# An audio tower kernel: the first and last pipeline turns written out in orders of their own

## What was changed

Each engine's call of `pipeline` over all 22 turns is replaced by a written list of steps for the first turns, `pipeline` over the middle ones (turn 6 to 16 or so), and a written list for the last ones. The step functions, the turn and the work stay as they are, and so do the banks and buffers; only the order on each engine, and which readers `freed` names, differ in the two lists. The start on PE, ACT, DVE and POOL, and the end on PE, ACT and DVE:

```diff
 @block.tensor
-            pipeline(pe, turn, range(BATCH + 6))
+            convolve(seq[0], 0, head=True)
+            convolve(seq[0], 1)
+            convolve(seq[0], 2)
+            convolve(seq[1], 0, ("z", seq[0]), head=True)
+            convolve(seq[1], 1, ("f", seq[0]))
+            turn_h(seq[0])
+            convolve(seq[1], 2, ("o", seq[0]))
+            convolve(seq[2], 0, ("z", seq[1]), head=True)
+            convolve(seq[2], 1, ("f", seq[1]))
+            turn_x(seq[0])
+            project(seq[0], "k", ("o", seq[1]), head=True)
+            project(seq[0], "q")
+            convolve(seq[3], 0, ("z", seq[2]), head=True)
+            convolve(seq[2], 2, ("k", seq[0]))
+            value_project(seq[0], ("f", seq[2]))
...
+            score(seq[0], 0, 2)
+            turn_x(seq[1], ("xb", seq[0]))
+            score(seq[0], 2, 0, ("s1", seq[0]), first=True)
...
+            pipeline(pe, turn, range(6, 18))
...
+            turn_x2(seq[14], ("up3", seq[13]))
+            turn_band(seq[15], 0, ("ot", seq[14]), head=True)
+            turn_band(seq[15], 2, ("dn", seq[13]))
+            turn_band(seq[15], 1, ("op", seq[14]))
+            up(seq[14], 3, ("x2b", seq[14]), head=True)
+            attend(seq[15], 0, ("tb0", seq[15]), head=True)
...
 @block.scalar
-            pipeline(act, turn, range(BATCH + 6))
+            tanh_z(seq[0])
+            tanh_f(seq[0])
+            half_forget(seq[0])
+            tanh_o(seq[0])
+            tanh_z(seq[1])
+            tanh_f(seq[1])
+            half_forget(seq[1])
+            norm1_ln(seq[0])
+            norm1_exp(seq[0])
+            tanh_o(seq[1])
+            norm1_rows(seq[0])
+            norm1_back(seq[0])
+            tanh_z(seq[2])
+            tanh_f(seq[2])
+            copy_k(seq[0])
+            copy_q(seq[0])
...
+            pipeline(act, turn, range(5, 17))
...
 @block.vector
-            pipeline(dve, turn, range(BATCH + 6))
+            recur_in(seq[0])
+            recur(seq[0])
+            recur_out(seq[0])
+            stats1(seq[0])
+            recur_in(seq[1])
+            recur(seq[1])
+            shift_rows(seq[0])
+            recur_out(seq[1])
+            recur_in(seq[2])
+            recur(seq[2])
+            products(seq[0], 0, 1, head=True)
...
+            pipeline(dve, turn, range(6, 17))
...
+            softmax_sum(seq[13])
+            softmax_rcp(seq[13])
+            score_add(seq[14], 1)
...
+            finish(seq[13])
+            attention_sum(seq[15])
+            attention_norm(seq[15])
+            route_max(seq[14])
...
 @block.gpsimd
-            pipeline(pool, turn, range(BATCH + 6))
+            local_products(seq[0], 3, head=True)
+            local_products(seq[0], 1)
+            local_products(seq[0], 2)
+            far_products(seq[0], 0)
+            far_products(seq[0], 1)
+            local_products(seq[1], 3, head=True)
...
+            pipeline(pool, turn, range(6, 17))
...
```

More of the change, by code:

```diff
@@ L346, in turn @@
                     store_out(a6)
-            pipeline(sp, turn, range(BATCH + 6))
+            load_x(seq[2])
+            load_x(seq[3])
+            write_values(seq[0])
+            load_x(seq[4])
+            read_near(seq[0])
+            read_far(seq[0])
+            write_attn(seq[0])
+            read_values(seq[0])
+            read_band(seq[0])
+            write_values(seq[1])
+            read_near(seq[1])
+            pipeline(sp, turn, range(5, 17))
+            read_far(seq[13])
+            write_attn(seq[13])
+            read_values(seq[13])
+            write_values(seq[14])
+            read_band(seq[13])
+            read_near(seq[14])
+            read_far(seq[14])
+            write_attn(seq[14])
+            read_values(seq[14])
+            read_band(seq[14])
+            write_values(seq[15])
+            read_near(seq[15])
+            read_far(seq[15])
+            store_out(seq[11])
+            write_attn(seq[15])
+            read_values(seq[15])
+            read_band(seq[15])
+            store_out(seq[12])
+            store_out(seq[13])
+            store_out(seq[14])
+            store_out(seq[15])
             sp.wait_ge(out_stored[0], 32 * BATCH // 2)
@@ new lines, in _ @@
+            project(seq[0], "k", ("o", seq[1]), head=True)
[3 more added lines that the diff above has]
+            value_project(seq[0], ("f", seq[2]))
+            convolve(seq[3], 1, ("v", seq[0]))
+            turn_h(seq[1], ("ht", seq[0]))
+            project(seq[0], "g")
+            score(seq[0], 1, 0, ("g", seq[0]), first=True)
+            score(seq[0], 1, 1)
+            score(seq[0], 1, 3)
@@ new lines, in _ @@
+            score(seq[0], 1, 2, last=True)
+            score(seq[0], 0, 1, ("z", seq[3]), first=True)
+            score(seq[0], 0, 0)
+            score(seq[0], 0, 2)
+            turn_x(seq[1], ("xb", seq[0]))
+            score(seq[0], 2, 0, ("s1", seq[0]), first=True)
+            score(seq[0], 0, 3, last=True)
+            score(seq[0], 2, 1, last=True)
+            turn_scores(seq[0], 1, ("q", seq[0]))
+            turn_scores(seq[0], 0, ("s0", seq[0]))
+            project(seq[1], "k", ("o", seq[2]), head=True)
@@ new lines, in _ @@
+            project(seq[1], "q", ("ts1", seq[0]))
+            turn_scores(seq[0], 2, ("s2", seq[0]))
+            value_project(seq[1], ("f", seq[3]))
+            convolve(seq[3], 2, ("k", seq[1]))
+            convolve(seq[4], 0, ("ts0", seq[0]), head=True)
+            project(seq[1], "g", ("ts2", seq[0]))
+            turn_h(seq[2], ("ht", seq[1]))
+            convolve(seq[4], 1, ("v", seq[1]))
+            score(seq[1], 1, 0, ("g", seq[1]), first=True)
+            score(seq[1], 1, 1)
+            score(seq[1], 1, 3)
@@ new lines, in _ @@
+            score(seq[1], 1, 2, last=True)
+            score(seq[1], 0, 1, ("z", seq[4]), first=True)
+            score(seq[1], 0, 0)
+            score(seq[1], 0, 2)
+            score(seq[1], 2, 0, ("s1", seq[1]), first=True)
+            score(seq[1], 0, 3, last=True)
+            score(seq[1], 2, 1, last=True)
+            turn_scores(seq[1], 1, ("q", seq[1]))
+            turn_x(seq[2], ("xb", seq[1]))
+            turn_scores(seq[1], 0, ("s0", seq[1]))
+            turn_scores(seq[1], 2, ("s2", seq[1]))
@@ new lines, in _ @@
+            turn_band(seq[0], 0, ("f", seq[4]), head=True)
+            turn_band(seq[0], 2)
+            project(seq[2], "k", ("o", seq[3]), head=True)
+            project(seq[2], "q", ("ts1", seq[1]))
+            turn_band(seq[0], 1, ("xb", seq[2]))
+            attend(seq[0], 0, ("tb0", seq[0]), head=True)
+            attend(seq[0], 2)
+            attend(seq[0], 1)
+            convolve(seq[4], 2, ("k", seq[2]))
+            turn_o(seq[0], ("pv", seq[0]))
+            convolve(seq[5], 0, ("ts0", seq[1]), head=True)
@@ new lines, in _ @@
+            out_project(seq[0], ("tb1", seq[0]))
+            value_project(seq[2], ("ot", seq[0]))
+            project(seq[2], "g", ("ts2", seq[1]))
+            convolve(seq[5], 1, ("v", seq[2]))
+            turn_h(seq[3], ("ht", seq[2]))
+            score(seq[2], 1, 0, ("g", seq[2]), first=True)
+            score(seq[2], 1, 1)
+            score(seq[2], 1, 3)
+            score(seq[2], 1, 2, last=True)
+            score(seq[2], 0, 1, ("z", seq[5]), first=True)
+            score(seq[2], 0, 0)
@@ new lines, in _ @@
+            score(seq[2], 0, 2)
+            pipeline(pe, turn, range(6, 18))
+            score(seq[14], 2, 0, ("s1", seq[14]), first=True)
+            score(seq[14], 0, 3, last=True)
+            score(seq[14], 2, 1, last=True)
+            turn_x(seq[15], ("op", seq[12]))
+            turn_band(seq[13], 0, ("v", seq[14]), head=True)
+            turn_scores(seq[14], 1, ("q", seq[14]))
+            turn_scores(seq[14], 0, ("s0", seq[14]))
+            turn_scores(seq[14], 2, ("s2", seq[14]))
@@ new lines, in _ @@
+            up(seq[12], 2, ("k", seq[15]))
+            turn_o(seq[13], ("pv", seq[13]))
+            up(seq[12], 1, ("ts2", seq[14]))
+            out_project(seq[13], ("up0", seq[12]))
+            value_project(seq[15], ("ot", seq[13]))
+            project(seq[15], "g", ("up1", seq[12]))
+            positions(seq[12], ("up2", seq[12]))
+            down(seq[12], 0, ("lg", seq[12]), head=True)
+            down(seq[12], 1)
+            down(seq[12], 2)
+            score(seq[15], 1, 0, ("g", seq[15]), first=True)
@@ new lines, in _ @@
+            score(seq[15], 1, 1)
+            score(seq[15], 1, 3)
+            score(seq[15], 1, 2, last=True)
+            score(seq[15], 0, 1, ("up3", seq[12]), first=True)
+            score(seq[15], 0, 0)
+            score(seq[15], 0, 2)
+            score(seq[15], 2, 0, ("s1", seq[15]), first=True)
+            score(seq[15], 0, 3, last=True)
+            score(seq[15], 2, 1, last=True)
+            turn_scores(seq[15], 1, ("q", seq[15]))
+            turn_scores(seq[15], 0, ("s0", seq[15]))
@@ new lines, in _ @@
+            positions(seq[14], ("up2", seq[14]))
```

(377 more changed lines are left out.)

43 lines of the change are left out of this document (added).

## The program it belongs to

```python
# 1. quasi-recurrent tokenizer: convolution of width 2, then a scan over 374 rows
z = tanh(conv(W_z, b_z)); f = sigmoid(conv(W_f, b_f)); o = sigmoid(conv(W_o, b_o))
c = f_t * c + (1 - f_t) * z_t;  h_t = o_t * c
# 2. sparse attention on layernorm(h): 8 heads of 16, offsets 0..32 and 48, 64, 96, 128, 192, 256
scores[o] = q . (k shifted by o) * (1 + scale_embed[o]) / 4 + bias[o, head]
out = softmax over offsets, times v shifted by o; h += (out * if_gain * sigmoid(gate)) @ W_out + b_out
# 3. routed feed-forward on layernorm(h): 64 experts with ONE shared FFN, top 2, capacity 128
probs = softmax(x @ router_w.T); keep = position of the token within its expert < 128
h += (sum of kept top-2 probs) * (gelu(x @ w1.T + b1) @ w2.T + b2)
```

## Where the time went without the edit

| what | value |
|---|---|
| time, median of 3 | 443.13 us (442.23 to 443.18) |
| the profiled execution | 445.57 us, its span 443.8 us |
| busy: PE, DVE, ACT, POOL | 416.6 us (94%), 384.3 (87%), 324.2 (73%), 372.8 (84%) |
| mean granted TensorE clock | 0.977 of full speed |
| chain that ended last, by engine | PE 71%, DVE 6%, POOL 6%, issue 4% |
| table loads of ACT | 40, 51.3 us |
| DMA | 56.08 MB, 126 GB/s |

### Profiler output for the unedited kernel

The page is one execution under the profiler, slowest core; times in us unless marked ns, Lnnn a source line. Parts: engine busy times, 40 slices in busy tenths (PEclk is TensorE's granted clock), DMA queues, the critical chain, the costliest instruction groups (busy, mean ns, idle before and its releaser), DMA issues.

```text
span 443.8 us, 12681 instructions
## 1 busy us (share of the span) xinstructions
PE 416.6 (94%) x4554; PEld 284.5 (64%) x4554; DVE 384.3 (87%) x873; ACT 324.2 (73%) x728; POOL 372.8 (84%) x389
## 2 busy tenths in 40 slices
PE   8768888999999999999999999999999999998884
PEld 5333545576767767676767767676767675757663
DVE  2247899999999999999999999999999999997562
ACT  3355776968788696868788797868788787867773
POOL 7529799999998989899898989899898999995611
PEclk9869999999999999999999999999999999999888
DMA  8303366372644627272644627272734546465200
GB/s 288 120 0 102 83 193 167 111 192 62 151 136 119 177 65 199 78 193 67 155 128 114 180 73 209 63 192 68 171 110 114 162 108 169 108 169 133 93 18 17
DMA packets 78702, 56.08 MB, mean 126 GB/s; under 512 B 28304, under 2 KB 71344, under 8 KB 78512
## 3 DMA queue, kind: packets, MB, share of 16 engines
q1 hardware_dynamic: 78640, 55.28, 45.9%
HBM read 35.56 MB, written 19.70 MB: 125 GB/s over the span
## 4 chain that ended last, share of the span: by engine, by line
PE 71%; DVE 6%; POOL 6%; issue 4%; ACT 2%; POOLq 0%; DVEq 0%; ACTq 0%
PE bank L417 18%; PE bank L506 8%; PE bank L483 8%; PE bank L393 5%; PE bank L367 5%; PE bank L445 5%; PE bank L368 4%; PE bank L433 4%; PE bank L425 3%; POOL fprod L1173 2%; DVE prod L886 2%; PE bank L475 2%; POOL prod L1188 2%; PE bank L401 2%; PE bank L385 2%
## 5 line engine op out<-in xcount | busy, mean ns | idle before, releaser
L1188 POOL TENSOR_TENSOR prod<-q,k 128x1496 f32<-128x1496 f32 x48 | 144.5, 3027 | 29.1 <-ACT k L653 15.8
L886 DVE SCALAR_TENSOR_TENSOR prod<-bank,par,k 128x1496 f32<-128x1496 f32 x80 | 141.0, 1765 | 5.1 <-ACT q L647 5.1
L417 PE MATMUL bank<-prod,ew 128*32 128x374 f32 x1024 | 87.7, 479 | 2.9 <-POOL prod L1188 1.8
L1173 POOL TENSOR_TENSOR fprod<-q,k 128x374 f32<-128x374 f32 (+6 forms) x112 | 80.1, 749 | 0.0
L417 PEld LDWEIGHTS bank<-prod,ew 128*32 128x32 f32 x1024 | 31.2, 109 | 47.7 <-issue 38.6
L754 ACT ACTIVATE hid<-bank,par 128x374 f32<-128x374 f32 x64 | 36.7, 574 | 27.2 <-PE bank L483 25.1
L587 ACT ACT_TABLE_LOAD x40 | 51.3, 1283 | 1.5 <-PEq L1322 0.7
L483 PE MATMUL bank<-x,par 128*128 128x374 f32 x128 | 49.3, 496 | 0.7 <-ACT x L707 0.7
L506 PE MATMUL bank<-par,hid 128*128 128x128 f32 x384 | 47.9, 276 | 0.3 <-ACT hid L754 0.3
L506 PEld LDWEIGHTS bank<-par,hid 128*128 128x128 f32 x384 | 45.9, 192 | 2.9 <-issue 0.4
L367 PE MATMUL bank<-xT,par 128*128 128x374 f32 x96 | 42.8, 529 | 2.7 <-DMA xT<-x_dram 2.6
(11 more groups left out here) (119 smaller groups left out, 877.7 us busy)
## 6 DMA issues: line engine op xcount, KB each, us to landing
band<-band_scratch SPq DMA_DIRECT2D x16, 768.0 KB, 4.9
band_scratch<-attn SPq DMA_DIRECT2D x64, 180.4 KB, 3.0
vnear<-v_scratch SPq DMA_DIRECT2D x48, 192.0 KB, 2.9
v<-v_scratch SPq DMA_DIRECT2D x32, 192.0 KB, 4.1
v_scratch<-vtok SPq DMA_DIRECT2D x16, 192.0 KB, 2.8
xT<-x_dram SPq DMA_DIRECT2D x16, 187.5 KB, 3.3
vfar<-v_scratch SPq DMA_DIRECT2D x16, 128.0 KB, 3.3
out_dram<-osb SPq DMA_DIRECT2D x16, 128.0 KB
```

Of the source, the lines that this page charges most:

```text
L417: done = mm(home(f"s{c}")[32 * g:32 * g + 32, lo:N], ew[:, c * CW + j, :], src[:, j, lo:N], start=first or only, stop=last or only)
L886: v.scalar_tensor_tensor(bass.AP(prod[c][:, :, :].tensor, part * N, [[CW * N, 128], [PARTS * N, w], [1, N]]), home("q")[:, 0:N].unsqueeze( ...
L1173: last = g.tensor_tensor(fprod[:, i, o:N], q[q_.s][:, o:N], k[q_.s][:, KPAD:KPAD + N - o], ALU.mult)
L1188: g.tensor_tensor(bass.AP(prod[c][:, :, :].tensor, part * N, [[CW * N, 128], [PARTS * N, w], [1, N]]), q[q_.s][:, :].unsqueeze(1).broadcas ...
```

## Expected

The prediction took the middle to be bound by TensorE, busy for 25.00 of 25 us, and left unchanged. Its sum was 443.1 - 8 (fill) - 3 (drain) = 432.1 us, predicted as 432 us, range 426 to 438 us.

## On the chip

Faster: a run takes 1.6% less time than it did.

The new kernel takes 435.64 us (434.97 to 436.61) and the old one 443.15 us (442.07 to 444.24), six runs each: a ratio of 0.9836, with an interval of 0.9813 to 0.9858, or 7.5 us less. The profiled execution of the new kernel took 434.99 us, with a span of 433.2 us. So about 3 us of the 10.6 belong to the two executions and not to the change. The two launches also begin differently: GpSimd's first setup step on the parameters starts at 10.14 us in the old trace and at 9.50 in the new one, before any changed order acts, and the third input lands at 16.85 and 16.52 us.

What follows compares the result with a forecast made beforehand.

Steps and rivals of the forecast that it cites:

- Carried to the end: All later turns: whatever the fill wins should last to the end, because they start that much earlier.
- The fill's size: First turns: first products at about 23.5 us, 7 us earlier; with 1 us around the second sequence, 8 us.
- One more microsecond from sequences 1 to 5: Fill: reordered steps around the second sequence may give 1 us more, making 8 us.
- Three microseconds from the drain: Last turns: mostly one sequence's chain of small steps that no order shortens; the new order was given 3 us.
- 8 + 3: The predicted gains in us: 8 from the fill and 3 from the drain, taken from 443.1 us.
- The feared other side: Second to fourth or last two sequences: a step held back eats the 8 us, drain grows 3: 446 us; slower 0.03.

## Afterwards

### Why the prediction was right, and where its sum was off

The forecast was 432 us (426 to 438), faster; 435.64 us was measured, 7.5 us less than the 443.15 of the old kernel.

**The main cause is the way of the first sequence to its q and k.** The turns of the middle are bound by TensorE (PE), busy for 25.00 of 25 us, and all start as much earlier as that way is done earlier. In the old order sequence 0 has its h at 11.94 us, but PE turns it to rows only at 21.16 us, behind the convolutions of sequence 2, whose input lands at 16.85 us. In the new one this turn runs at 12.57 us, the layernorm steps run during the wait for that input and during its convolutions, and GpSimd starts its first products at 22.57 and not at 30.52 us. A kernel with the old order of steps in which only sequence 0's layernorm and copies were moved, and PE was kept busy with matmuls on zeros in its wait for that input, took 436.15 us against 443.60 of the old kernel beside it (0.9831), about as much less as the whole change (0.9836). The equal times are in part a coincidence, as that kernel has the old drain, and a clock held up by matmuls that the new kernel lacks. That the other moved steps of the fill give little stands on the traces: the products of sequence 10 start at 254.7 us in that kernel and at 254.5 in the new one.

**Carried to the end: right.** The forecast said that what the fill wins lasts. The first products of sequences 10 and 15 start 8.0 and 8.1 us earlier, after a lead of 7.95 us at sequence 0; 0.33 us of it is no work of the change, since the third input landed that much earlier in the new trace. With the layernorm alone moved the lead was 4.64 us at the first sequence and 4.64 at the last.

**The fill's size: about right, but its cause was told by half.** The forecast gave the whole fill 8 us; the timed runs give it 5.5 to 6.5. It put the first products at 23.5 us, and they start at 22.57, or 6.05 us after the third input lands, where the old trace has 13.67. It named the clock without giving it a term, yet had it in the sum unsaid: its 19.3 us for the end of sequence 2's convolutions takes them at full clock, while they took 4.31 us in the old trace and 2.62 in the new one. The old order with matmuls on zeros in PE's waits, where the granted clock was then 1.00 and not 0.72 and 0.62, takes 10.28 us from landing to products, and the kernel 440.67 us against 443.22. So 3.4 of the 7.6 us between the old and the new trace are what the old trace lost to a clock of 1.2 GHz, and the other 4.2 are order.

The 3.4 us are two things. One half, 1.7 us, is the stretch around PE's wait of 3.69 us for the layernorm: in both traces of the old fill the clock fell within that wait, and the new order, which has no such wait, takes the loss away with it. The other half is the stretch after the wait of 2.20 to 2.45 us for the third input. This wait stands in the new order too. The clock fell after it in two of the six traces that have it, in the old kernel's and in the one with the layernorm alone moved, and not in the other old fill, which took 11.97 us, nor in the three of the new one. So nothing shows that the new order prevents this fall, and 1.7 us of the 7.6 may be the luck of two executions: without them 5.9 us are left, which lies between the 5.5 and 6.5 of the timed runs. The Trainium skill, "TensorE: Matmul & The Clock Gate", Part 1, says that this clock gate has two levels and goes by how busy the array has lately been; by that rule, the traces agree as far as the longer wait goes (idle PE was followed by the lower level, and filling the idle time kept the higher one), and after the shorter wait the level fell in some executions only.

With the layernorm alone moved, and one stretch of the lower clock left, the kernel took 438.31 us against 443.22 and 8.33 us from landing to products. The last 2.3 us to the new fill's 6.05 are 1.5 of clock and 0.8 of ScalarE's order (the xn copy behind another sequence's tanh).

**One more microsecond from sequences 1 to 5: too much.** The forecast gave the reordered steps around the second sequence 1 us. In the new trace sequence 1's products do start 8.6 us early and not 7.95, but at sequence 4 the lead is 8.0 again. From sequence 0 to sequence 15 the lead grows by 0.10, 0.18 and 0.35 us in the three traces with the new fill, and changes by at most 0.04 in the four others without it, so these steps gave 0.1 to 0.35 us. What took back the rest between sequences 2 and 4 stays open.

**Three microseconds from the drain: mis-sized.** The new drain alone took 442.19 us against 443.22 (0.9976, interval 0.9961 to 0.9992), so 1.0 us. The profiles show only 0.2 to 0.3 us as order: from the first to the last start of the last four outputs it is 38.4 us in the two traces of the new order and 38.6 to 38.7 in the three of the old one in which the clock stays up. In the other three of the old order the clock fell once or twice in the drain, and it took 39.8, 41.5 and 41.0 us. The rest of the 1.0 us could thus be runs of the old drain in which the clock fell, or chance within the interval. The granted clocks lean to the first: their mean is 0.989 over ten runs with the new drain alone (0.984 to 0.992) and 0.987 over 26 of the old kernel (0.981 to 0.994). But these ranges overlap, and whether the new order makes such stretches rarer stays open. The forecast's own sentence, that the drain is one sequence's chain which no order shortens much, held; the 3 us beside it didn't follow from it. The output of sequence 13 still ends right before the last band is turned (407.5 us, 8.3 us earlier, with 8.0 of it from the fill).

The sum thus reads, in the place of 8 + 3: 5.5 to 6.5 us from the fill and 1.0 from the drain, by the timed runs. The new fill with the old drain took 437.12 us against 443.60 in one set of four runs (6.5 us less) and 438.64 against 443.22 in another (4.6 us less), 5.5 us less over all eight. With the first set the parts add up to the 7.5 us of the whole change; with all eight, 1 us stays open. The forecast of 432 us was too low by 3.6 us: 2.0 of it is the drain's term, the rest the fill's, and the range of 426 to 438 us was wide enough to hold it.

The feared other side, new waits of the second to fourth or last two sequences that eat up the gain, would have shown as a shrinking lead: it stays at 7.7 to 8.6 us over all 16 sequences' first products.

### What to carry to other kernels

In a software pipeline whose middle is bound by one engine, follow the first item alone from input to the first work of the bound stage: a step of it that stands, in program order, behind another item's still missing input is the first to move ahead. Here the time won by it lasted to the end, and one such move was most of the value of a long hand-written start. A lead at a later item may vanish by the next turn, so judge it some turns into the middle, and judge a drain by its length at equal clock. Two single profiles can differ by 2 to 3 us through the clock in the drain (38.7 and 41.5 us with the same order of it), which is more than the order gave there. If the profile of the kernel before is slower than its timed runs, as here, a difference read from it is too large.

### What the runs showed of the hardware that was not expected

- Useless matmuls in waits of a few microseconds paid: 17 of them made this kernel 2.55 us faster (0.9945, 0.9924 to 0.9966) with no other change, since the real matmuls behind them ran at 2.4 and not at 1.2 GHz. Four projections at the start took 2.83 us at the lower clock and 1.46 to 1.50 at the higher one.
- The same instructions don't always meet the same clock. In two traces of the old fill PE waited 2.45 us for the third input; the clock fell after it in one (13.67 us from the landing of that input to the first products) and not in the other (11.97 us). The new fill had a low stretch around 46 to 49 us in its trace, and the new fill with the old drain had one at 47.6 to 51.0 us in one trace and none there in another; the time from landing to first products was 6.05 us each time.
- Launches begin differently: the third input landed between 16.46 and 17.77 us over eight traces, with the same work ahead of it on the DMA queues.
